# Chunk stage of a token tower: gate applied to the mixed spectrum, one inverse product per batch, residual added by an identity product

## What was changed

- The gate multiplies the mixed spectrum instead of the rows after the inverse transform. `apply_gate` reads the mixing product in PSUM and the gate in SBUF and writes the operand of the inverse product, so the copies of ScalarE (`mix_copy`) and the buffers `total` are gone.
- Real and imaginary parts of a tile now lie on two halves of the partitions, 64 each, two chunks of 29 bins padded to 32. The mixing takes eight products of 64 columns of weights per batch instead of four of 116. The inverse takes one product of 512 columns per batch instead of four of 256.
- The input rows are added by a second product of 512 columns, the identity times the rows, into the same PSUM bank; ScalarE then copies the sum to `z` (`keep`). GpSimd's addition and ScalarE's copy of the rows to `z` are gone.
- GpSimd gathers straight from the index table, with no copied index, into a ring of eight row buffers (four before); a buffer is freed by the inverse product of its batch.
- The loops are unrolled in full. On ScalarE the GELU of the next pair stands ahead of the second gate copy.

The diff, cut to its core:

```diff
-    rows = 4 * HIGH
-    idft_high = np.zeros((rows, 2, 2, P))
+    idft_high = np.zeros((P, P))
     for r in range(2):
-        for tile in range(2):
-            for c in range(2):
-                at = (tile * 2 + c) * HIGH
-
-                idft_high[at:at + HIGH, r, tile, c * CHUNK:(c + 1) * CHUNK] = 0.5 * inv[r][LOW:]
+        for c in range(2):
+            at = r * 64 + c * 32
+            idft_high[at:at + HIGH, c * CHUNK:(c + 1) * CHUNK] = 0.5 * inv[r][LOW:]
...
-        rows = [st.sb(f"rows{i}", [P, 2, 2 * D]) for i in range(4)]
-        tile_idx = [st.sb(f"tile_idx{i}", [P, 2], I32) for i in range(4)]
+        RING, LANE = 8, 32
+        rows = [st.sb(f"rows{i}", [P, 2, 2 * D]) for i in range(RING)]
         high = [st.sb(f"high{i}", [P, DH, 2, 2, 4, PAD + HIGH]) for i in range(2)]
         conv = [st.sb(f"conv{i}", [P, DH, 2, 8, HIGH]) for i in range(2)]
-        act_in = [st.sb(f"gelu{i}", [P, DH, 2, 2, 4 * HIGH]) for i in range(2)]
-        mix = [st.sb(f"mix{i}", [4 * HIGH, 2, D]) for i in range(2)]
-        spread = st.sb("spread", [P, DH * 8, CHUNK])
+        act_in = [st.sb(f"gelu{i}", [P, DH, 2, 4, 2, LANE]) for i in range(2)]
+        mix = [st.sb(f"mix{i}", [P, 2 * D]) for i in range(2)]
+        spread = st.sb("spread", [P, DH * 4, 2, 2, LANE])
         gate = [st.sb(f"gate{i}", [P, 2 * D]) for i in range(4)]
-        total = [st.sb(f"total{i}", [P, 2 * D]) for i in range(4)]
         spec_ps = st.banks("spec", 2)
...
+        def need(eng, sem, step):
+            if step >= 0:
+                eng.wait_ge(sem, step + 1)
...
-            def gather(s, slot):
-                nc.gpsimd.tensor_copy(tile_idx[slot][:, :], k.idx[:, bass.ds(s * 2, 2)]).then_inc(idx_ready, 1)
-                pool.wait_ge(idx_ready, s + 1)
-                pool.sem_inc(k.pool_waited, 1)
+            for s in range(BATCHES):
+                if s >= RING:
+                    pool.wait_ge(back_mm, s - RING + 1)
+                    pool.sem_inc(k.pool_waited, 1)
                 for t in range(2):
-                    nc.gpsimd.indirect_dma_start(rows[slot][:, t, :], None, k.table[:, :],
-                                                 bass.IndirectOffsetOnAxis(ap=tile_idx[slot][:, t:t + 1], axis=0),
-                                                 bounds_check=CODES - 1).then_inc(rows_gathered[slot], 16)
-
-            def z_add(s, c):
-                pool.wait_ge(summed, done(s))
-                pool.sem_inc(k.pool_waited, 1)
-                nc.gpsimd.tensor_tensor(k.z[:, bass.ds(s * 2 * D, 2 * D)], k.z[:, bass.ds(s * 2 * D, 2 * D)],
-                                        total[c % 4][:, :], ALU.add).then_inc(z_done, 1)
-
-            def free_slot(s):
-
-                pool.wait_ge(dft_done, done(s))
-                pool.sem_inc(k.pool_waited, 1)
-                pool.wait_ge(kept, done(s))
-                pool.sem_inc(k.pool_waited, 1)
-
-            pool.wait_ge(started, 1)
-            for c in range(4):
-                gather(c, c)
-            for c in range(4):
-                free_slot(c)
-                gather(c + 4, c)
-            with pool.Fori(0, BATCHES // 4 - 2) as i:
-                for c in range(4):
-                    free_slot(4 * i + (c + 4))
-                    gather(4 * i + (c + 8), c)
-                    z_add(4 * i + c, c)
-            for s in range(BATCHES - 8, BATCHES):
-                if s + 4 < BATCHES:
-                    free_slot(s + 4)
-                z_add(s, s)
+                    nc.gpsimd.indirect_dma_start(rows[s % RING][:, t, :], None, k.table[:, :],
+                                                 bass.IndirectOffsetOnAxis(ap=k.idx[:, s * 2 + t:s * 2 + t + 1], axis=0),
+                                                 bounds_check=CODES - 1).then_inc(rows_gathered[s % RING], 16)
...
-            def mixing(s, u, pair, pair_par):
-
+            def mixing(s):
+
+                pair, u = s // 2, s % 2
                 if u == 0:
-                    pe.wait_ge(gelu_done, done(pair))
-                pe.wait_ge(mixed_copied, done(s - 2))
-                for r in range(2):
+                    pe.wait_ge(gelu_done, pair + 1)
+                need(pe, gated, s - 2)
+                for t in range(2):
                     for c in range(DH):
-                        mm = nc.tensor.matmul(mix_ps[0:4 * HIGH, u, r * D:(r + 1) * D], act_in[pair_par][:, c, r, u, :],
-                                              pw[:, r, c, :], start=c == 0, stop=c == DH - 1)
+                        for r in range(2):
+                            mm = nc.tensor.matmul(mix_ps[r * 64:(r + 1) * 64, u, t * D:(t + 1) * D],
+                                                  act_in[pair % 2][:, c, r, u * 2 + t, :, :].rearrange("p a l -> p (a l)"),
+                                                  pw[:, r, c, :], start=c == 0, stop=c == DH - 1)
                 mm.then_inc(mixed, 1)
 
-            def inverse(s, u):
-                pe.wait_ge(mixed_copied, done(s))
-                pe.wait_ge(summed, done(s - 2))
-                for t in range(2):
-                    for r in range(2):
-                        mm = nc.tensor.matmul(back_ps[:, u, t * D:(t + 1) * D], k.idft_high[:, r, t, :], mix[u][:, r, :],
-                                              start=r == 0, stop=r == 1)
-                mm.then_inc(back_mm, 1)
...
+            def inverse(s):
+                if s < 0:
+                    return
+                pe.wait_ge(gated, s + 1)
+                need(pe, z_done, s - 2)
+                nc.tensor.matmul(back_ps[:, s % 2, :], k.idft_high[:, :], mix[s % 2][:, :], start=True, stop=False)
+                nc.tensor.matmul(back_ps[:, s % 2, :].rearrange("p (t n) -> p t n", t=2), k.ident,
+                                 rows[s % RING][:, :, D:2 * D], start=False, stop=True).then_inc(back_mm, 1)
...
+            for s in range(4):
+                spectrum(s)
+                if s == 1:
+                    gate_up(0)
+            gate_turn(0)
+            gate_turn(1)
+            for pair in range(PAIRS):
+                s = 2 * pair
+                spectrum(s + 4)
+                mixing(s)
+                spectrum(s + 5)
+                inverse(s - 1)
+                gate_up(pair + 1)
+                mixing(s + 1)
+                gate_turn(s + 2)
+                inverse(s)
+                gate_turn(s + 3)
+            inverse(BATCHES - 1)
...
-                nc.scalar.activation(k.z[:, bass.ds(s * 2 * D, 2 * D)].rearrange("p (t n) -> p t n", t=2),
-                                     rows[slot][:, :, D:2 * D], ACT.Copy).then_inc(kept, 1)
...
+                for r in range(2):
+                    ins = nc.scalar.activation(spread[:, :, r, :, :], gate_ps[:, 0:DH * 8].rearrange("p (q a) -> p q a", a=2)
+                                               .unsqueeze(3).to_broadcast([P, DH * 4, 2, LANE]), ACT.Tanh, scale=0.5 / CHUNK)
+                ins.then_inc(gate_ready, 1)
...
-            def mix_copy(s, u):
-                act.wait_ge(mixed, done(s))
-                act.wait_ge(back_mm, done(s - 2))
-                nc.scalar.activation(mix[u][:, :, :].rearrange("p r n -> p (r n)"), mix_ps[0:4 * HIGH, u, :],
-                                     ACT.Copy).then_inc(mixed_copied, 1)
...
+            def keep(s):
+                if s < 0:
+                    return
+                act.wait_ge(back_mm, s + 1)
+                nc.scalar.activation(k.z[:, s * 2 * D:(s + 1) * 2 * D], back_ps[:, s % 2, :], ACT.Copy).then_inc(z_done, 1)
...
+                unpack(s + 4)
+                unpack(s + 5)
+                tap0(pair + 2)
+                gate_fn(pair + 1)
+                keep(s - 1)
+                gate_copy(s + 2)
+                gelu(pair + 1)
+                gate_copy(s + 3)
+                keep(s)
+            keep(BATCHES - 1)
...
-            def sum_up(s, slot):
-                dve.wait_ge(back_mm, done(s))
-                dve.wait_ge(gate_copied, done(s))
-                if not (isinstance(s, int) and s < 4):
-                    dve.wait_ge(z_done, done(s - 4))
-                nc.vector.scalar_tensor_tensor(out=total[slot][:, :], in0=gate[slot][:, :], scalar=1.0,
-                                               in1=back_ps[:, slot % 2, :], op0=ALU.add, op1=ALU.mult).then_inc(summed, 1)
...
+            def apply_gate(s):
+                dve.wait_ge(mixed, s + 1)
+                dve.wait_ge(gate_copied, s + 1)
+                need(dve, back_mm, s - 2)
+                nc.vector.scalar_tensor_tensor(out=mix[s % 2][:, :], in0=gate[s % 4][:, :], scalar=1.0,
+                                               in1=mix_ps[:, s % 2, :], op0=ALU.add, op1=ALU.mult).then_inc(gated, 1)
...
+            for pair in range(PAIRS):
+                marks = [0] * 4
+                convolve(pair + 1, marks, (1, 2, 3))
+                apply_gate(2 * pair)
+                convolve(pair + 1, marks, (4, 5, 6))
+                apply_gate(2 * pair + 1)
```

(147 more changed lines are left out.)

78 lines of the change are left out of this document (18 added, 60 removed).

## What the kernel has to compute

```python
chunks = x.reshape(B, nc, C, D)                      # C = 64, D = 256, 4 chunks a batch
Xh = jnp.fft.rfft(chunks, axis=2)                    # 33 bins
X_low, X_high = (Xh[:, :, :k, :], Xh[:, :, k:, :])   # k = 4, so 29 high bins
...
def _causal_conv(x, dw, pw):                         # 7 taps along the bins, per channel
    y = gelu(depthwise_conv(x, dw), approximate=False)
    return einsum('ncl,oc->nol', y, pw)              # 256 x 256 mixing
H_r = _causal_conv(X_high.real, dw_r, pw_r)
H_i = _causal_conv(X_high.imag, dw_i, pw_i)
g = jax.nn.sigmoid(chunks.mean(axis=2) @ gate_w.T)[:, :, None, :]
A_high = jax.lax.complex(H_r * g, H_i * g) + X_high
...
Y = jnp.fft.irfft(concatenate([A_low_fused, A_high], axis=2), n=C, axis=2)
```

## The kernel as it stood

| | |
|---|---|
| device time, median of 3 runs | 1214.74 us (1212.8 to 1216.04) |
| profiled execution: own time, span | 1218.1 us, 1216.2 us |
| granted TensorE clock, mean of the span | 0.888 |
| busy TensorE (PE) | 942.0 us, 77% |
| busy VectorE (DVE) | 723.2 us, 59% |
| busy ScalarE (ACT) | 522.7 us, 43% |
| busy GpSimd (POOL) | 569.5 us, 47% |
| VectorE taps, 384 operations | 173.3 us busy |
| GpSimd additions to `z`, 32 | 48.0 us busy |

### Profiler output for the unedited kernel

One profiled execution on the slowest core, in us unless ns is written; L12 is line 12 of the kernel. 1 busy time (PEld: TensorE's weight loads), 2 busy tenths in 40 slices (PEclk: granted clock), 3 DMA queues, 4 the chain that ended last, 5 costly groups with the idle time before them and its releaser, 6 DMA issues. The chain is left out here.

```text
span 1216.2 us, 19253 instructions
## 1 busy us (share of the span) xinstructions
PE 942.0 (77%) x5248; PEld 784.6 (65%) x5248; DVE 723.2 (59%) x2302; ACT 522.7 (43%) x1261; POOL 569.5 (47%) x533
## 2 busy tenths in 40 slices
PE   5996689999869999599999995675767675676661
PEld 4986577777657888378888884454545454555451
DVE  6775569999907777558888886533333333333300
ACT  4122457666515655257767663232322222223220
POOL 2221867767210000112222221577777877787774
PEclk9998589999979999879999998788887879888886
DMA  6011263333010000002222223577777777777763
GB/s 208 36 52 55 84 206 89 86 87 87 8 30 1 0 0 1 9 1 102 96 79 78 78 94 131 133 140 147 150 142 141 152 141 152 141 155 140 152 129 39
DMA packets 66191, 113.99 MB, mean 94 GB/s; under 512 B 8244, under 2 KB 45620, under 8 KB 66152
## 3 DMA queue, kind: packets, MB, share of 16 engines
q0 software_dynamic: 29776, 55.07, 25.4%
q1 hardware_dynamic: 36376, 58.47, 14.6%
HBM read 73.27 MB, written 40.24 MB: 93 GB/s over the span
## 5 line engine op out<-in xcount | busy, mean ns | idle before, releaser
L1565 POOL DMA_INDIRECT out_rows<-e_y,e_si x128 | 204.4, 1597 | 66.1 <-issue 46.8
L719 DVE SCALAR_TENSOR_TENSOR b_conv<-b_high,bw_dw,b_conv 128x232 f32<-128x232 f32 x384 | 173.3, 524 | 15.7 <-ACT b_conv L637 15.7
L1551 POOL DMA_INDIRECT e_x<-token_rows,e_gi x128 | 138.2, 1080 | 50.0 <-issue 38.8
L1616 PE MATMUL e_ps_x<-const,e_x 128*128 128x128 f32 x256 | 50.9, 332 | 135.6 <-DMA e_x<-token_rows,e_gi 135.5
L1616 PEld LDWEIGHTS e_ps_x<-const,e_x 128*128 128x128 f32 x256 | 33.8, 165 | 158.7 <-DMA e_x<-token_rows,e_gi 128.6
L1675 ACT ACTIVATE e_xT<-e_ps_x 128x512 f32<-128x512 f32 x64 | 38.2, 597 | 194.5 <-PE e_ps_x L1616 194.5
L495 POOL DMA_INDIRECT b_rows<-code_table,b_tile_idx x64 | 87.8, 1372 | 38.0 <-POOL b_tile_idx L491 27.1
L1773 DVE TENSOR_TENSOR e_hidden<-e_ps_up,e_gate 128x256 f32<-128x256 f32 x64 | 27.2, 425 | 130.0 <-PE e_ps_up L1627 79.2
L1636 PE MATMUL e_ps_down<-e_w,e_hidden 128*128 128x256 f32 x256 | 97.3, 517 | 3.5 <-DVE e_hidden L1773 3.0
L1691 ACT ACTIVATE e_y<-e_ps_down,e_wcol 128x256 f32<-128x256 f32 x128 | 53.7, 471 | 100.1 <-DMA out_rows<-e_y,e_si 65.1
L1627 PE MATMUL e_ps_gate<-e_xT,e_w 128*128 128x256 f32 x256 | 84.4, 462 | 0.7 <-ACT e_xT L1675 0.7
(11 more groups left out here) (194 smaller groups left out, 2389.6 us busy)
## 6 DMA issues: line engine op xcount, KB each, us to landing
e_w<-in_experts SPq DMA_DIRECT2D x64, 384.0 KB, 3.8
token_rows<-d_x SPq DMA_DIRECT2D x16, 648.0 KB, 3.5
out_rows<-d_res SPq DMA_DIRECT2D x16, 512.0 KB, 4.2
code_table<-z SPq DMA_DIRECT2D x16, 256.0 KB, 2.0
z<-in_codes_T SPq DMA_DIRECT2D x4, 512.0 KB, 7.5
e_x<-token_rows,e_gi POOLq DMA_INDIRECT x128, 4.2
out_rows<-e_y,e_si POOLq DMA_INDIRECT x128
z<-in_tok_W SPq DMA_DIRECT2D x4, 256.0 KB, 5.3
```

What stands on the lines that cost most here:

```text
L719: ins = nc.vector.scalar_tensor_tensor(out=acc, in0=high[par][:, c, r, :, :, tap:tap + HIGH].rearrange("p u q l -> p (u q) l"), scalar=dw[ ...
L1551: nc.gpsimd.indirect_dma_start(x[slot][:, hf, :], None, k.token_rows[:, :], bass.IndirectOffsetOnAxis(ap=gi[slot][:, hf:hf + 1], axis=0), ...
L1565: nc.gpsimd.indirect_dma_start(out[:, :], bass.IndirectOffsetOnAxis(ap=si[c % ROUND][:, hf:hf + 1], axis=0), y[par][:, hf, :], None, bound ...
L1616: mm = nc.tensor.transpose(x_ps[par][:, h * CAP + hf * P:h * CAP + (hf + 1) * P], x[slot][:, hf, h * P:(h + 1) * P], k.ident)
```

## Expected

VectorE was taken to bound the chunk stage before the change, TensorE after it, at about 11.2 us per pair. 1214.7 - 13 (steady pairs) - 5 (start) = 1197 us, range 1186 to 1211 us.

## Measured

Change in run time: -2.5%.

The changed kernel takes 1182.72 us (median of 4 runs, 1182.11 to 1186.79) against 1214.76 us before (4 runs): ratio 0.9745, 95% interval 0.9719 to 0.977. The profiled execution took 1182.9 us with a span of 1180.9 us, 35.3 us shorter than the span before; the profiled execution before was at the upper end of its runs, so its span shows some 3 us more than the medians do.

A forecast was written before the change was run, and what follows sets the result against it.

The forecast's parts named there:

- The main cause, taps: Chunk stage: without GpSimd's addition to z, VectorE saves 1.0 us per batch, 2.0 per pair, needing about 10.1 us per pair.
- The products: TensorE in the chunk stage: inverse keeps its streamed columns, mixing doubles to 16 half-width instructions; TensorE stays near 11.0 to 11.2 us per pair.
- The rival that the halves would not overlap: TensorE mixing costs about 1.8 us more per batch, pair 14.7 us, kernel near 1249 us; slower by over 0.3% given 0.11.
- The steady sum: Steady chunk stage: a pair goes from 12.13 to about 11.2 us, 0.9 us over 14 pairs, 13 us in all.
- The start: Chunk stage start: VectorE, idle 12.44 us, waits only for the mixing product, and gathers come earlier; 5 us gained.
- The end of the stage: End of the chunk stage: the drain keeps its length, about 12 us; no gain was put down.
- the drain of the pipeline: End of the chunk stage: it keeps its length, about 12 us.
- it all passes on, since the stages run one after the other: Whole kernel: the chunk stage's gains of 13 and 5 us reach the kernel time in full, 1214.7 to 1197 us.

## Review

### Why the forecast had the direction and the steady state right and the size wrong

The kernel took 1182.7 us instead of 1214.8, 32 us less, where 17.7 us were forecast. The largest single cause is that GpSimd no longer adds to `z` while VectorE computes taps: that addition taken out alone saved 13.8 us. The two profiled executions are 35.3 us apart, and their gain lies in four places: 13.1 us in the steady pairs (13 forecast), 10.0 us at the start of the stage (5 forecast), 9.4 us in the handover to the attention stage and in that stage (nothing forecast), and 2.8 us elsewhere.

**The main cause, taps (VectorE's multiply-adds of the convolution) freed of GpSimd's additions: right.** The forecast said that GpSimd's addition of 128x512 to `z` holds up one of VectorE's taps by 1.0 us per batch, and that without it TensorE bounds the stage at about 11.2 us per pair of batches instead of 12.13. Measured: a run of 12 taps takes 4.53 us instead of 5.54, no tap is longer than 460 ns where 28 had been about 1465 ns, TensorE is busy in all 50 us of a window in which VectorE is busy 46.4, and a pair takes 11.00 us. With the addition alone taken out of the kernel before (`z` then lacks the gated sums), it took 1200.7 us against 1214.45, and the pair 11.5 us; with 28 such additions put back into the changed kernel, it took 1209.6 us against 1182.7. That the new order and products bring the pair from 11.5 on to 11.0 us is what remains, and was not isolated. The price of 1.0 us holds for the place where the addition stood: put back at other moments, right behind a gather, one addition cost 1.5 us on average, and a pair took 13.45 us.

The Trainium skill, "SBUF — State Buffer", section "Who interferes with whom", states that a VectorE instruction with two inputs in SBUF contends with a GpSimd instruction that reads SBUF, for a port pair that it calls an exclusive lock. The trace agrees in that each of the 28 long taps of the kernel before, which have two inputs in SBUF, ends 0.25 to 0.26 us after an addition ends, and that the gated operation, which takes one input from PSUM, was 0.67 to 0.69 us in all kernels. The same section says that the order of issue decides who blocks; with the additions put back, 24 taps that began 0.4 to 0.7 us before the addition still ended behind it, so here the measurement decides.

**The products: right.** Sixteen mixing instructions on halves of the partitions were to take about as long as eight full ones, by a row of the attention stage (16 in 2.00 us). They took 1.95 us against 1.89. The rival that the halves would not overlap, with about 1.8 us more per batch and 1249 us in all (2.6 us over 15 pairs, where the forecast's own sum takes 14), did not come true.

**The steady sum: right, its size partly by luck.** 13 us were forecast for 14 pairs, 0.9 us each; from the start of the third pair's taps to the end of the last ones it was 13.1 us. The pair gained more than forecast, 1.13 us, which would have made about 15.8 us. But the fourth pair took 14.68 us instead of 11.0 (164.64 to 179.32 us): TensorE waited 1.92 us for a gather there, and its granted clock was 0.79 from 171 to 179 us. These two errors nearly cancelled.

**The start: 5 us forecast, 10.0 measured.** The forecast named both mechanisms, the first gated operation that waits for the mixing product alone and the earlier gathers, and gave them 5 us together, without a row from which the 5 us were worked out. The gathers are worth about 5 us by themselves, and what remains is as much again. The row that would have told it is a gather of 14.83 us in the trace before (136.98 us): GpSimd's transfer is held up until 0.9 us after VectorE's unbroken taps end, and with it the forward transform that stood ahead of the first inverse product. Without the copied indices 12 gathers had been issued by that time instead of 10, and the one held up was no longer waited for. With the first eight batches gathered directly in the old kernel, the first gated sum came 4.9 us earlier, at 158.44 us instead of 163.34. The other 5.1 us lie between that kernel and the changed one (third pair's taps at 159.04 and 153.91 us): the first taps start 1.0 us earlier (132.09 against 133.06), and VectorE waits 2.74 us for the mixing product instead of 7.48 us for the inverse. This half is read from the traces and was not isolated.

**The end of the stage: nothing forecast, 9.4 us measured.** The forecast took the drain of the pipeline as equal and stopped there: that part held (0.4 us). What it left out is that GpSimd no longer has the last word. GpSimd closes the stage with a drain, a record that ends 5.3 us behind its last work. Before, its last work was the last addition to `z`, so the 5.3 us stood between the stages; in the changed kernel the drain is over 25.6 us before the last write of `z`. The handover to the attention stage's first copy shrank from 7.06 to 2.23 us, TensorE idled 3.40 us there instead of 9.77, and the granted clock of the next stage's first 10 us was 1.00 instead of 0.65 of 2.4 GHz. The attention stage, whose code is the same, was 4.6 us shorter. With nothing but a last wait put on GpSimd in the changed kernel, the time from the last write of `z` to the next stage's first transfer was 6.6 us instead of 1.9, the clock 0.69 and the attention stage 4.8 us longer. That kernel took 1188.7 us instead of 1182.7; the two intervals overlap, and 4.2 us of the profiled loss came back in the stage behind attention. Neither the additions nor the loops make the handover long: from the last gated sum to the first transfer it was 6.9 us without any addition and 8.2 us before, where the last addition itself takes 1.3 us, and with unrolled loops the old kernel took 1214.43 us against 1214.45, with a handover as long as before.

The handover itself is thus shown. The 4.6 us of the attention stage go with a lower clock at its start, but the idle time does not settle that clock: with the additions put back into the changed kernel TensorE idled 3.41 us, as in the changed kernel, and yet the clock of the first 10 us was 0.83 and the attention stage took 151.7 us instead of 149.0. With only the first gathers changed in the old kernel it idled 9.77 us, as before, and yet the clock was 0.79 instead of 0.65 and the stage took 151.3 us instead of 153.6. What else sets the clock there stays open.

So two steps failed, both by the two profiled executions. The term for the start was too small by 5.0 us. And "it all passes on, since the stages run one after the other" put nothing down for what lies behind the chunk stage's own work, where 9.4 us were gained: 4.8 us because GpSimd's drain left the handover, and 4.6 us in the attention stage, whose granted clock at the start was higher. Another 2.3 us are spread over the later stages and stay unexplained.

### What to carry to other kernels

Before a GpSimd operation is put beside VectorE, look at VectorE's longest instruction and not at its mean: here the median tap was 448 ns before and 454 ns after, and one tap in fourteen at 1465 ns was the price of an addition that looked free. When a change moves work between engines, ask which engine now ends the stage last, and how its drain and the idle time of TensorE change. In the two profiles 9.4 us lay there, more than a third of what the stage itself gained; the run that put the drain back lost 6.0 us of the kernel's time, with intervals that overlap. And read single long instructions at the start of a stage: the one gather of 14.8 us said more than the idle time that it led to.

### What the hardware showed that was not expected

- A GpSimd gather can be held up behind unbroken VectorE taps, and its record then ends about 0.9 us after the last tap: at 151.81 us after taps that ended at 150.9 us before, at 146.41 after 145.53 in the changed kernel, at 151.84 after 150.95 with the first gathers direct. This is not confined to the start. In the changed kernel 13 of the 64 gathers take over 2 us, one in nearly every pair (2.1 to 2.4 us in the steady state), and in the old kernel without additions 14 do (2.3 or 3.7 us in the steady state); all of them end 0.88 to 0.92 us after a run of taps ends. Most other gathers beside the same kind of taps take 1.0 to 1.2 us. Which gather is held up, and by what, I have not isolated.
- GpSimd's drain at the end of the stage ends 5.3 us after GpSimd's last work or wait in every kernel: its record is 5.29 us long behind a bare wait, and 6.6 us (with the last addition) and 8.4 us (with the last gathers) where it begins before that work has run. It is no record of the ordinary views and shows as a wait for the next stage's start.
- All 56 taps that were held up, 28 in the kernel before and 28 with the additions put back, end 0.25 to 0.27 us after an addition ends. So the price of an addition of 1.3 to 1.6 us depends on when the tap began: 1.0 us over the usual 0.45 us in the kernel before, and up to 1.8 us where the tap began beside a gather that the addition followed at once.
- The stage behind attention has the same code in all kernels. It took 249.7 us in the kernel before and in the changed one, but 245.4 to 245.5 us with the additions put back, with the first gathers direct and with the last wait on GpSimd. The cause is open.
